# A decoder layer on one core: another order of work ahead of the attention, in its last piece, and in the transition to the expert tiles

## The edit

Three parts. In the transition, GpSimd makes the second map and starts the gather of slot tile 7 in its pass 1, ahead of the store of slot tile 0, and not at the head of pass 2; VectorE makes `token_of`, and the output of slot tile 2, right after the second map and ahead of the norm of slot tile 1, and reads slot tile 5's indices earlier. In the attention, four stages of the last piece, the sum of piece 5, the second choice and the three marks of the first routing each stand one step later. Ahead of the attention, ScalarE does `keys(2)`, `x1_features(0)` and `queries(0)` before the key table's second chunk, the waits on the chunks are split, and two of four filler matmuls (`stay_warm`) are dropped.

```diff
@@ -89,13 +89,14 @@
 RPARTS = tuple(min(j1 - j0, KD) for _, j0, j1 in PIECES)
 AHEAD_OF_SCORES = {"moments": 23, "normalise": 21, "turn": 17, "keys": 16, "key_weights": 15, "sum": 12, "invert0": 11,
                    "invert1": 10, "values": 10, "pool": 9, "times": 8, "attention": 9, "add": 8, "x1": 7, "x1_turn": 6, "queries": 5}
+LATE_OF_LAST = ("add", "x1", "x1_turn", "queries")
 FIRST_STEPS = {
     2: {"invert0": 0, "invert1": 1, "pool": 2, "times": 2, "attention": 2, "add": 3, "x1": 4, "x1_turn": 4, "queries": 5},
     3: {"turn": 1, "keys": 2, "key_weights": 3, "sum": 5, "invert0": 6, "invert1": 7, "values": 5, "pool": 8, "times": 9, "attention": 9, "add": 10, "x1": 10, "x1_turn": 11,
         "queries": 12},
     4: {"turn": 8, "keys": 9, "key_weights": 10, "sum": 12, "invert0": 14, "invert1": 15, "values": 13, "pool": 16, "times": 16,
         "attention": 16, "add": 17, "x1": 18, "x1_turn": 19, "queries": 20},
-    5: {"moments": 13, "normalise": 14, "turn": 15, "keys": 16, "key_weights": 17, "sum": 19, "invert0": 20, "invert1": 21, "values": 21,
+    5: {"moments": 13, "normalise": 14, "turn": 15, "keys": 16, "key_weights": 17, "sum": 20, "invert0": 20, "invert1": 21, "values": 21,
         "pool": 22, "times": 23, "attention": 23, "add": 25, "x1": 26, "x1_turn": 27, "queries": 28}}
 
 
         return None
     if p in FIRST_STEPS:
         return FIRST_STEPS[p].get(stage)
-    return (p - 1) * 2 * QUADS - 2 - AHEAD_OF_SCORES[stage]
+    late = 1 if p == NP - 1 and stage in LATE_OF_LAST else 0
+    return (p - 1) * 2 * QUADS - 2 - AHEAD_OF_SCORES[stage] + late
 
 
 def piece_at(stage, H):
@@ -642,6 +644,7 @@
 
             def keys_table(b, c):
                 pool.wait_ge(made, MADE)
+                pool.wait_ge(kv_made, b * KD + c)
                 pool.wait_ge(k_evicted, 1)
                 heads = k_rows[:, c, b].rearrange("p (h k) -> p h k", h=1).to_broadcast([P, HC, SC])
                 pool.tensor_tensor(kbd[:, b, c], heads, hmask.rearrange("p (h k) -> p h k", k=1).to_broadcast([P, HC, SC]),
@@ -827,9 +830,6 @@
                 pool.tensor_tensor(rstd[:, t % 4, c:c + 1], veps[:, t % 2, c:c + 1], mhalf[:, 0:1], ALU.pow).then_inc(rstd_out, 1)
 
             for t in range(LAST_TILE):
-                if t + AHEAD == FIRST:
-                    map_tiles(1)
-                    load_tile(FIRST)
                 if t == 0:
                     load_base(1)
                 invert(t)
@@ -842,6 +842,9 @@
                 if t == LAST_TILE - 1:
                     outer_shift(LAST_TILE - 2)
                 add_bias(t + 1)
+                if t == 1:
+                    map_tiles(1)
+                    load_tile(FIRST)
                 if 1 <= t < LAST_TILE - 1:
                     pool.wait_ge(o_ready, t)
                     store_tile(t - 1)
@@ -1022,10 +1025,10 @@
             act.mul(mask_b[0:SC, :], mask_raw, MASKED).then_inc(mask_made, 1)
             keys_table(0, 0)
             context_values()
+            keys(2)
+            x1_features(0)
+            queries(0)
             keys_table(0, 1)
-            x1_features(0)
-            keys(2)
-            queries(0)
             exponentials(0)
             key_weights(2)
             exponentials(1)
@@ -1276,7 +1279,7 @@
                     first_top(0)
                 if H == RANKS_STEP - 6:
                     first_hot(0)
-                if H == RANKS_STEP - 3:
+                if H == RANKS_STEP - 2:
                     second_choice(0)
                 if H == RANKS_STEP:
                     first_map()
@@ -1288,11 +1291,11 @@
                 if H == RANKS_STEP + 8:
                     dve.wait_ge(pos_mm, 1)
                     dve.tensor_copy(first_token_of, table_psum(0)).then_inc(table_ready, 1)
-                if H == RANKS_STEP + 3:
+                if H == RANKS_STEP + 4:
                     mark_positions(0)
-                if H == RANKS_STEP + 4:
+                if H == RANKS_STEP + 5:
                     mark_columns(0)
-                if H == RANKS_STEP + 5:
+                if H == RANKS_STEP + 6:
                     mark_tokens(0)
             steps = [0]
 
@@ -1556,6 +1559,7 @@
             add_input(1)
             indices(3)
             indices(4)
+            indices(5)
             mark_positions(LAST)
             mark_columns(LAST)
             mark_tokens(LAST)
@@ -1563,6 +1567,11 @@
             row(inner_norm(0))
             sum_row(1)
             later_map()
+            dve.wait_ge(pos_mm, LAST + 1)
+            dve.tensor_tensor(token_of[:, 0:P], table_psum(LAST), first_token_of, ALU.add).then_inc(table_ready, 1)
+            weigh_output(2)
+            add_input(2)
+
             def last_tokens():
                 dve.wait_ge(load_ready, SLOT_TILES)
                 for n in range(2):
@@ -1594,18 +1603,16 @@
                 outer_norm(t - 2)
                 if t + 2 == FIRST:
                     dve.wait_ge(map_ready, 2 * MAPS)
-                if 4 < t + 2 < SLOT_TILES:
+                if 5 < t + 2 < SLOT_TILES:
                     indices(t + 2)
                 if t == LAST_TILE - 2:
                     last_tokens()
                 if t == LAST_TILE - 1:
                     mark_same()
                     last_input()
-                if t == 2:
-                    dve.wait_ge(pos_mm, LAST + 1)
-                    dve.tensor_tensor(token_of[:, 0:P], table_psum(LAST), first_token_of, ALU.add).then_inc(table_ready, 1)
-                weigh_output(t)
-                add_input(t)
+                if t > 2:
+                    weigh_output(t)
+                    add_input(t)
                 sum_row(t)
             last_row()
             inner_row(LAST_TILE - 1)
@@ -1731,8 +1738,10 @@
                     if (n * CT + j0) * QUADS == H:
                         pe.wait_ge(qT_ready, p + 1)
                 if H == 0:
+                    pe.wait_ge(kv_made, 1)
+                    pe.wait_ge(mask_made, 1)
+                if H == QUADS // KD:
                     pe.wait_ge(kv_made, KD)
-                    pe.wait_ge(mask_made, 1)
                 if H >= 2:
                     pe.wait_ge(exp_ready, H - 1)
                 for t in range(TILES - 3):
@@ -1870,7 +1879,7 @@
             values(1)
             x1_features(0)
             pe.wait_ge(k_evicted, 1)
-            stay_warm(pa[:, 1, 0:P], 4)
+            stay_warm(pa[:, 1, 0:P], 2)
             queries(0)
             stay_warm(pa[:, 1, 0:P], 1)
             scores(0)
```

## What the kernel has to compute

```python
def reference(x, ctx, mask, ...):            # x (2, 1024, 256), ctx (2, 77, 256), float32
    x = _layernorm(x + _L0_attn_ref(x, ...))         # linear attention: cumsums along the sequence
    x = _layernorm(x + _L0_xattn_ref(x, ctx, ctx, mask, W_q, W_k, W_v, W_o))
    x = _layernorm(x + _L0_ffn_ref(x, ...))          # 8 experts, top 2 of each token

def _L0_attn_ref(hidden, ...):
    h = _layer_norm(hidden, gamma, beta)
    keys, values = h @ Wk.T + bk, h @ Wv.T + bv
    w = jnp.exp((keys @ Wka.T + bka) / jnp.sqrt(256))
    w = w / jnp.cumsum(w, axis=1)
    return jnp.cumsum(w * keys, axis=1) * values

def _L0_xattn_ref(query, key, value, mask, W_q, W_k, W_v, W_o):   # 16 heads of 16
    scores = jnp.einsum('bhqd,bhkd->bhqk', Q, K) / jnp.sqrt(16.)
    scores = jnp.where(mask, -jnp.inf, scores)
    out = jnp.einsum('bhqk,bhkd->bhqd', softmax(scores), V)       # then merged @ W_o.T

def _L0_ffn_ref(hidden, router_w, router_b, w1, b1, w2, b2, ln_w, ln_b):
    logits = flat @ router_w.T + router_b
    topk_vals, topk_idx = jax.lax.top_k(logits, 2)
    topk_w = softmax(topk_vals)
    for e in range(8):
        cw = jnp.sum(jnp.where(topk_idx == e, topk_w, 0.0), axis=-1)
        y = gelu(flat @ w1[e].T + b1[e]) @ w2[e].T + b2[e]
        out = out + y * cw[:, None]
    return _layernorm(out + hidden, ln_w, ln_b)
```

## Baseline

| | |
|---|---|
| time, median of 3 runs | 516.15 us (515.45 to 518.09) |
| the profiled execution: its own time / its span | 515.19 us / 513.4 us |
| TensorE matmul busy | 488.7 us (95%), x3306 |
| TensorE weight load busy | 440.1 us (86%) |
| VectorE busy | 359.4 us (70%), x1034 |
| ScalarE busy | 266.0 us (52%), x879 |
| GpSimd busy | 268.5 us (52%), x409 |
| granted TensorE clock, mean of the execution | 0.991 |
| DMA | 93.84 MB, mean 183 GB/s |

### Profiler output for the unedited kernel

How to read it: one execution, slowest core, us unless ns; L and a number is a source line. 1 busy time by engine, 2 the same in 40 slices (tenths; PEclk the granted TensorE clock), 3 DMA queues, 4 the chain that set the end, 5 groups by cost and what they waited for, 6 DMA issues and landing times.

```text
span 513.4 us, 10963 instructions
## 1 busy us (share of the span) xinstructions
PE 488.7 (95%) x3306; PEld 440.1 (86%) x3306; DVE 359.4 (70%) x1034; ACT 266.0 (52%) x879; POOL 268.5 (52%) x409
## 2 busy tenths in 40 slices
PE   6999999999999899999989999999999999999990
PEld 6778787888888688999879999999999999999990
DVE  5988596685759885348777776676667666676674
ACT  5766778585866677653333443344433443344320
POOL 4324343232323524156467777676667666667556
PEclk9999999999999999999999999999999999999996
DMA  8059722745565535465167776655666566666420
GB/s 238 14 165 349 238 75 76 259 161 179 169 225 172 198 132 189 135 235 190 40 212 233 241 222 224 221 192 190 230 217 213 179 229 221 228 200 217 142 58 1
DMA packets 57536, 93.84 MB, mean 183 GB/s; under 512 B 12143, under 2 KB 49273, under 8 KB 52359
## 3 DMA queue, kind: packets, MB, share of 16 engines
q1 hardware_dynamic: 50231, 80.05, 46.3%
q0 software_dynamic: 5616, 12.82, 8.7%
q10 hardware_dynamic: 1632, 0.27, 0.3%
HBM read 65.64 MB, written 30.32 MB: 187 GB/s over the span
## 4 chain that ended last, share of the span: by engine, by line
PE 32%; DVE 21%; issue 17%; POOL 16%; DMA 6%; ACT 4%; POOLq 1%; DVEq 0%; ACTq 0%; SPq 0%
PE psum_b L1645 7%; PE psum_a L1744 5%; PE psum_v L1779 5%; POOL routing L803 4%; POOL out L812 4%; DVE routing L1506 3%; DMA work<-weighed_outputs,routing 3%; POOL work L799 2%; PE psum_m L1797 2%; DVE work L1520 2%; POOL front_then_w_ring L757 2%; DMA weighed_outputs<-work 2%; POOL work L794 2%; DVE work L1522 2%; PE psum_c L1765 2%
## 5 line engine op out<-in xcount | busy, mean ns | idle before, releaser
L1048 ACT ACTIVATE front_then_w_ring<-psum_b,front_then_w_ring 128x128 f32<-128x128 f32 x160 | 45.5, 369 | 72.4 <-PE psum_b L1898 71.1
L1048 ACT ACTIVATE front_then_w_ring<-psum_a,front_then_w_ring 128x128 f32<-128x128 f32 x152 | 43.4, 368 | 73.4 <-PE psum_a L1898 69.9
L1898 PEld LDWEIGHTS psum_b<-front_then_w_ring 128*128 128x128 f32 x640 | 74.6, 192 | 0.9
L1898 PE MATMUL psum_b<-front_then_w_ring 128*128 128x128 f32 x640 | 75.1, 275 | 0.0
L1923 PE MATMUL psum_v<-expert_w,front_then_w_ring 128*128 x320 | 72.6, 379 | 0.9 <-DVE work L1501 0.9
L1898 PEld LDWEIGHTS psum_a<-front_then_w_ring 128*128 128x128 f32 x608 | 70.9, 192 | 0.9
L1898 PE MATMUL psum_a<-front_then_w_ring 128*128 128x128 f32 x608 | 71.2, 275 | 0.0
L931 ACT ACTIVATE work<-psum_a,score_max 128x77 f32<-128x77 f32 x256 | 62.2, 335 | 15.9 <-DVE score_max L1237 15.8
L1923 PE MATMUL psum_c<-expert_w,front_then_w_ring 128*128 x304 | 69.1, 380 | 0.4 <-issue 0.4
L1923 PEld LDWEIGHTS psum_v<-expert_w,front_then_w_ring 128*128 128x128 f32 x320 | 59.3, 190 | 8.4 <-issue 1.1
L1923 PEld LDWEIGHTS psum_c<-expert_w,front_then_w_ring 128*128 128x128 f32 x304 | 56.2, 190 | 7.4 <-issue 0.6
(11 more groups left out here) (262 smaller groups left out, 880.3 us busy)
## 6 DMA issues: line engine op xcount, KB each, us to landing
front_then_w_ring<-in_w1b SPq DMA_DIRECT2D x39, 1028.0 KB
weighed_outputs<-routing SPq DMA_DIRECT2D x16, 1024.0 KB, 6.3
expert_w<-in_w SPq DMA_DIRECT2D x8, 1024.0 KB, 10.6
weighed_outputs<-work SPq DMA_DIRECT2D x37, 128.0 KB
token_rows<-front_then_w_ring SPq DMA_DIRECT2D x16, 128.0 KB
token_rows<-routing SPq DMA_DIRECT2D x1, 1152.0 KB, 5.3
second_buffers<-in_x SPq DMA_DIRECT2D x4, 256.0 KB, 4.8
front_weights_then_tail<-in_b SPq DMA_DIRECT2D x1, 1024.0 KB, 9.4
```

Source lines behind the costliest of these rows:

```text
L1048: last = act.activation(hidT[t % 2][:, c, :], src[:, n, q * P:(q + 1) * P], ACT.Gelu, bias=bias[:, c:c + 1])
L1898: last = pe.matmul(dst[:, n, q * P:(q + 1) * P], w1[:, k, c * P:(c + 1) * P], xtT[t % 2][:, k, :], start=(k == 0), stop=(k == KD - 1))
```

## A guess before measuring

The prediction took TensorE to set the end, its matmuls busy 200.00 of 200 us from 300 to 500 us. Terms 2.46 + 0.65 + 0.3, or 3.4 us, took 516.15 to 512.8 us, expected between 511.0 and 515.2 us.

## Measured

Change in run time: -1.2%.

| | before | after |
|---|---|---|
| time, median | 516.58 us (515.45 to 518.09, 4 runs) | 511.13 us (510.13 to 511.86, 4 runs) |
| ratio after to before | | 0.9875 (0.9844 to 0.9906) |
| the profiled execution: time / span | 515.19 / 513.4 us | 510.51 / 508.8 us |
| TensorE matmul busy | 488.7 us (95%) | 488.2 us (96%) |

What follows compares the result with a forecast made beforehand.

Steps and rivals of the forecast that it cites:

- the attention's last piece: Attention, 150 to 190 us: moves by one step spread VectorE's work, take none away, some step receives it; counted 0.3 us.
- TensorE sets the end: Whole kernel: TensorE matmuls busy 200.00 of 200 us from 300 to 500 us, so reaching expert tiles sooner arrives whole.
- The forecast's own ceiling for this term: Attention's last piece: TensorE busy 37.58 of 40 us from 150 to 190 us, so at most 2.4 us can be had.
- Transition, 2.46 us: Transition: weighing output about 2 us and gathering about 4 us sooner removes TensorE waits of 0.87 and 1.59 us.
- the store of tile 0 and the next inverse: Transition, GpSimd: both follow the moved gather of slot tile 7, with no later start than before.
- Ahead of the attention, 0.65 us: Before the attention: ScalarE evicts x1 features directly behind the transpose, queries start about 0.7 us sooner; counted 0.65 us.
- The way to the slower side: Attention and transition: late maxima cost TensorE some 2 us, late norm of slot tile 1 and stores more; 517.2 us.

## Afterwards

### Why the prediction had the direction right and the size wrong

The forecast was 512.8 us from 516.15 us, 0.66% less; measured was 511.13 us against 516.58 us, a ratio of 0.9875 (0.9844 to 0.9906). The gain is 5.45 us by the medians, 1.6 times the 3.4 us that were forecast, and 1.25% by the ratio, nearly double. The main cause is one term, the attention's last piece: 0.3 us were counted and 2.43 us came.

- *TensorE sets the end, so its saved waits arrive whole.* Right. Three stretches of its stream became 0.37, 2.43 and 2.33 us shorter, together 5.13 us, and the rest after them stayed equal (19.27 and 19.25 us). The ratio's interval would allow 4.9 to 8.1 us; what lies above 5.13 us, if anything, is not placed.
- *The step that failed: "the moves by one step spread that work but take none of it away, and some step will receive it; I count 0.3 us", in the last piece.* It measured 2.43 us. With only the attention's part of the change in the kernel before, the stretch from the last turn of the attention's output to the first up projection fell from 40.66 to 38.24 us, and the time by a ratio of 0.9957 (0.9929 to 0.9985). The argument took the sum of VectorE's work for the cost. What counted was how long VectorE worked between one step's maximum and the next, since ScalarE's exponentials wait for the maximum and TensorE's transposes for the exponentials. Before, two maxima stood 4.72 us apart, with the last piece's add and statistics between them, while the next steps had room: ScalarE stood 2.88 us for the later one and TensorE then 0.83 us for ScalarE; after, the distances are 2.07 and 2.73 us, and no step with the received work makes TensorE wait. In the changed kernel the add put back alone cost 1.60 us, the marks of the first routing put back alone 0.85 us, together 2.45 us. The second choice put back alone, into the step that now holds the add, cost 1.28 us: there the fear that another step would receive the work is right, and moving the choice along is what avoids it. The distance does not decide by itself, though. In the kernel before, maxima 3.29 and 3.03 us apart (160.53, 163.82 and 166.85 us) made TensorE wait for no exponentials, and maxima 3.04 us apart (185.05 and 188.09 us) did, for 0.69 us. Behind the maximum at 163.82 us TensorE had eight matmuls of a projection (1.97 us, at 165.47 us) to do before it needed more exponentials; that such work is what hides a distance is read from the rows and was not tested.
- *The forecast's own ceiling for this term, "at most 2.4 us", was the 2.4 us in which TensorE was not busy from 150 to 190 us.* It fits the 2.43 us by luck. One wait in it, 0.58 us ahead of the last turn, stayed (0.57 us after). The other three, of 0.83, 0.32 and 0.69 us (1.84 us), went, and the stretch became 2.43 us shorter, 0.6 us more than the waits that the profile listed. The section on the hardware below says why.
- *Transition, 2.46 us: two waits of TensorE, 0.87 us for slot tile 2's weighed output and 1.59 us for slot tile 7's rows.* Right in mechanism: both waits went. The output was weighed 2.2 us sooner and the gather started 3.4 us sooner against TensorE, where 2 and 4 us were estimated. The size, 2.33 us (2.31 us with only this part of the change in the kernel before), is near in part by luck, as two things that the forecast did not count cancel. From start to start the two waits and a stand of 0.39 us behind the gathered rows had cost 3.4 us of TensorE (1.04, 1.76 and 0.61 us more between starts at 251.34, 256.15 and 261.48 us than the same work takes without a wait), and 1.2 us came back by the same count (at 260.01 and 264.32 us after). What came back is a wait of 0.57 us for slot tile 8's rows, a tile later, with 0.21 us behind it: GpSimd's next gather stands behind an inverse that waits for VectorE, and TensorE, no longer held at tile 7, now reaches tile 8 sooner. The forecast also let the store of tile 0 and the next inverse start no later than before; counted from the first up projection the inverse started 1.4 us sooner and the store 1.3 us later (44.34 us for 43.08 us), and no wait of TensorE is listed for either.
- *Ahead of the attention, 0.65 us by evicting the x1 features before the key table's second chunk.* Measured 0.37 us. The first scores do start 0.69 us sooner, counted from the first turn of the attention's output (6.80 us before, 6.11 us after). Then TensorE's next weight load stands 0.56 us for VectorE, whose chain of reciprocal, running sum and product for the next piece the change did not touch, and 0.3 us of the lead are lost there. The term looked at ScalarE alone and not at who ends the next wait. Nor need all of the 0.69 us belong to the eviction: the fillers ahead of the queries took TensorE 1.06 us before and 0.61 us after, and no run separates the two.
- *The way to the slower side, later maxima in the steps that take the moved work, and a late norm of slot tile 1.* The cost did not come. No wait of TensorE is listed between 170 and 210 us. The norm of slot tile 1 did start later, by 1.8 us counted from the first up projection (41.14 us for 39.34 us), but its store still started 1.4 us sooner (49.32 us for 50.70 us), because GpSimd no longer had the map and the gather behind the store of tile 0.

The Trainium skill, in "Perfetto Trace Analysis", section "Optimization Strategy" under "Identifying Performance Opportunities", says to look for the gaps of the busiest engine within a regime and at which semaphore ends each. The runs here agree: the three listed gaps between 170 and 190 us, 1.84 us together, are where the missed 2.43 us lay, and TensorE's waits in that stretch of the trace before show them, with ScalarE as releaser.

### What to carry to other kernels

Where work for later is hung into a pipelined loop, judge a move by the distance between two of the operations that the next engine waits for, held against the work that the bound engine has in the meantime, and not by the engine's sum: 2 us of VectorE work moved by one step, with none removed, was worth 1.6 us, most of it only because the next step's own extra work was moved along (1.28 us were lost with that work left there). List the bound engine's waits in the stretch and follow each back by two engines; the sum of those that the move ends, taken from start to start, is the term. And when a wait is removed, look for the next one on the same chain: here slot tile 8's gather after slot tile 7's, and VectorE after ScalarE ahead of the attention.

### What the runs showed of the hardware

A wait of TensorE cost more than the idle time that the profile lists for it. With the second choice put back into the step of the add, the listed wait is 0.95 us. The first matmul ahead of it and the first behind it start 1.98 us apart (172.84 and 174.82 us), and the same two 0.86 us apart without the wait (173.27 and 174.13 us): 1.12 us more. With the marks put back, the listed 0.70 us goes with 0.85 us more between starts (0.99 us for 0.14 us), and that is what the whole stretch lost. In the kernel before, the waits of 0.83, 0.32 and 0.69 us go with 1.00, 0.48 and 0.85 us more between starts than the same matmuls have after, 2.33 of the stretch's 2.43 us. So 0.15 to 0.2 us come on top of each wait, in which the last matmuls ahead of the wait count as busy, though in a stream the next would have started under them. The Trainium skill, in "Perfetto Trace Analysis", section "Tensor Engine Instruction (MATMUL, LD_WEIGHTS)", says that the profiler computes a matmul's end from its size and does not observe it; these rows agree, as the same four matmuls are given 1.03 us before a wait and in the stream, where the next one starts after 0.86 us. Starts are the safer ruler on TensorE.

Two filler matmuls fewer ahead of the queries left the granted clock of the first 30 us at 1.00, the 2.4 GHz level, as before; TensorE stood 0.50 us before and 0.51 us after ahead of the transpose of the x1 features.
